# A graph layer on one core: second edge layer computed feature-major, attention logits as small matrix products, and the edge chunks grouped 28, 24, 20, 16, 10, 6

## The edit

In the second layer the product is turned: the weights are now the stationary operand and the whole octet (512 columns) the moving one, so that the result has features on the partitions. Its bias goes from a product of three bf16 parts to the bias operand of ScalarE's SiLU. The logits are no longer a multiplication and a sum on VectorE but four products of `e2` with a two-column `wa`, and ScalarE's tanh reads them from PSUM. `e2` is turned back by four transposes into the PSUM bank `turn_ps`, which it shares with the turned one-hot matrices, and the message is made from there, one tick later than before. In TensorE's tick the A products come first; the block numbers for the A products and for the sum by node are loaded together, 16 registers per tick instead of 8. The chunks are grouped 28, 24, 20, 16, 10, 6 instead of 24, 20, 18, 16, 14, 12, which gives 17, 15, 13, 11, 8, 6 octets instead of 15, 13, 12, 11, 10, 9, still 70. The preparation of the three-part bias on GpSimd and its way through HBM go away.

```diff
-    BINS = [24, 20, 18, 16, 14, 12]
+    BINS = [28, 24, 20, 16, 10, 6]
...
-        wa = sb("wa", [P, F])
+        wa = sb("wa", [2 * F, 2])
...
-        tile_bin = [sb(f"tile_bin{g}", [1, octets[g] * OCT], i16) for g in range(NBINS)]
+        tick_bins = sb("tick_bins", [1, TICKS + 1, 2, OCT], i16)
...
# ScalarE
             def silu2(k):
                 act.wait_ge(z2_made, k + 1)
                 if k >= 2:
-                    act.wait_ge(message_made, k - 1)
-                nc.scalar.activation(e2[k % 2][:, :, :].rearrange("p t f -> p (t f)"), z2_ps[:, :],
-                                     ACT.Silu).then_inc(e2_made, 1)
+                    act.wait_ge(e2_turned, k - 1)
+                nc.scalar.activation(e2[k % 2][:, :], z2_ps[:, :], ACT.Silu, bias=be2_col[:, :]).then_inc(e2_made, 1)
...
-                nc.scalar.activation(att[k % 2][:, :], logit[k % 2][:, :], ACT.Tanh,
+                nc.scalar.activation(att[k % 2][:, :], z2_ps[:, 0:OCT], ACT.Tanh,
                                      bias=ba_col[:, 1:2], scale=0.5).then_inc(att_made, 1)
...
                     silu1(k - 2)
+                if 0 <= k - 1 < NOCT:
+                    copy_turned(k - 1)
                 if 0 <= k - 3 < NOCT:
                     attention(k - 3)
-                if 0 <= k - 1 < NOCT:
-                    copy_turned(k - 1)
# VectorE
-            def weigh(k):
-                d = k % 2
-                dve.wait_ge(e2_made, k + 1)
-                nc.vector.tensor_tensor(ewa[d][:, :, :], e2[d][:, :, :],
-                                        wa[:, :].rearrange("p (t f) -> p t f", t=1).to_broadcast([P, OCT, F]),
-                                        ALU.mult).then_inc(ewa_made, 1)
-
-            def sum_logit(k):
-                d = k % 2
-                dve.wait_ge(ewa_made, k + 1)
-                nc.vector.tensor_reduce(logit[d][:, :], ewa[d][:, :, :], axis=AX.X, op=ALU.add).then_inc(logit_made, 1)
-
             def messages(k):
                 d = k % 2
                 dve.wait_ge(att_made, k + 1)
+                dve.wait_ge(e2_turned, k + 1)
                 if k >= 2:
                     dve.wait_ge(added, k - 1)
                 nc.vector.scalar_tensor_tensor(message[d][:, :, :],
                                                att[d][:, :].rearrange("p (t a) -> p t a", a=1).to_broadcast([P, OCT, F]),
-                                               1.0, e2[d][:, :, :], ALU.add, ALU.mult).then_inc(message_made, 1)
+                                               1.0, turn_ps[:, :].rearrange("p (t f) -> p t f", f=F),
+                                               ALU.add, ALU.mult).then_inc(message_made, 1)
...
                 if k < NOCT:
                     node_numbers(k)
-                if 0 <= k - 3 < NOCT:
-                    weigh(k - 3)
-                    sum_logit(k - 3)
+                if 0 <= k - 4 < NOCT:
+                    messages(k - 4)
                 if k < NOCT:
                     which_node(k)
-                if 0 <= k - 3 < NOCT:
-                    messages(k - 3)
# TensorE
             def turn_one_hots(k):
                 pe.wait_ge(of_node_made, k + 1)
+                if k >= 3:
+                    pe.wait_ge(message_made, k - 2)
...
             def load_bins(k):
-                g, o = bin_of_octet[k], k - first_octet[bin_of_octet[k]]
-                if o == 0:
-                    pe.wait_ge(map_made, g + 1)
-                _, bins_of[k] = nc.values_load_multi_w_load_instructions(
-                    tile_bin[g][0:1, o * OCT:(o + 1) * OCT], [pe.engine], min_val=0, max_val=(NB - 1) * F,
+                for g in range(NBINS):
+                    if k == first_octet[g] + 1:
+                        pe.wait_ge(map_made, g + 1)
+                _, bins = nc.values_load_multi_w_load_instructions(
+                    tick_bins[0:1, k, :, :].rearrange("p a t -> p (a t)"), [pe.engine], min_val=0, max_val=(NB - 1) * F,
...
+                bins_of["A"], bins_of["sum"] = bins[0:OCT], bins[OCT:2 * OCT]
...
             def second_layer(k):
                 pe.wait_ge(e1_made, k + 1)
                 if k:
-                    pe.wait_ge(e2_made, k)
-                nc.tensor.matmul(z2_ps[:, :], ones_bf[0:PARTS, :], be2_rows[:, :], start=True, stop=False)
+                    pe.wait_ge(att_made, k)
+                nc.tensor.matmul(z2_ps[:, :], we2[:, :], e1[k % 2][:, :], start=True, stop=True).then_inc(z2_made, 1)
+
+            def logits(k):
+                pe.wait_ge(e2_made, k + 1)
                 for q in range(OCT // 2):
-                    last = nc.tensor.matmul(z2_ps[:, q * P:(q + 1) * P], e1[k % 2][:, q * P:(q + 1) * P], we2[:, :],
-                                            start=False, stop=(q == OCT // 2 - 1))
-                last.then_inc(z2_made, 1)
+                    last = nc.tensor.matmul(z2_ps[:, 2 * q:2 * q + 2], e2[k % 2][:, q * P:(q + 1) * P], wa[:, :],
+                                            start=True, stop=True)
+                last.then_inc(logit_made, 1)
+
+            def turn_e2(k):
+                pe.wait_ge(of_edge_made, min(k + 3, NOCT))
+                if k:
+                    pe.wait_ge(message_made, k)
+                for q in range(OCT // 2):
+                    last = nc.tensor.transpose(turn_ps[:, q * P:(q + 1) * P], e2[k % 2][:, q * P:(q + 1) * P], ident[:, :])
+                last.then_inc(e2_turned, 1)
...
+                if 0 <= k - 2 < NOCT:
+                    a_products(k - 2)
                 if 0 <= k - 3 < NOCT:
                     second_layer(k - 3)
-                    if 0 <= k - 2 < NOCT:
-                        a_addresses(k - 2)
-                elif 0 <= k - 2 < NOCT:
-                    a_addresses(k - 2)
-                if 0 <= k - 2 < NOCT:
-                    a_products(k - 2)
-                if 0 <= k - 4 < NOCT:
-                    add_by_node(k - 4)
+                if k >= 1:
+                    load_bins(k)
                 if 0 <= k - 2 < NOCT:
                     turn_z1(k - 2)
                 if 0 <= k - 1 < NOCT:
                     turn_one_hots(k - 1)
-                    load_bins(k - 1)
+                if 0 <= k - 3 < NOCT:
+                    logits(k - 3)
+                if 0 <= k - 1 < NOCT:
+                    a_addresses(k - 1)
+                if 0 <= k - 4 < NOCT:
+                    add_by_node(k - 4)
+                if 0 <= k - 3 < NOCT:
+                    turn_e2(k - 3)
```

More of the change, by code:

```diff
@@ L121, in graph_layer @@
         window_rows = dram("window_rows", [EXTRA, FW], bf16)
-        be2_dram = dram("be2_dram", [PARTS, OCT * F], bf16)
         binned = [dram(f"binned{g}", [octets[g] * OCT * P, FW]) for g in range(NBINS)]
@@ L144, in graph_layer @@
         we2 = sb("we2", [2 * F, 2 * F])
-        be2_row = sb("be2_row", [1, 2, F])
-        be2_parts = sb("be2_parts", [1, PARTS, OCT, F], bf16)
-        be2_rows = sb("be2_rows", [PARTS, OCT * F], bf16)
+        be2_col = sb("be2_col", [2 * F, 1])
         wn1 = sb("wn1", [2 * F, 2, 2 * F])
@@ L238, in graph_layer @@
         e1 = [sb(f"e1_{s}", [P, OCT * F]) for s in range(2)]
-        e2 = [sb(f"e2_{s}", [P, OCT, F]) for s in range(2)]
-        ewa = [sb(f"ewa{s}", [P, OCT, F]) for s in range(2)]
-        logit = [sb(f"logit{s}", [P, OCT]) for s in range(2)]
+        e2 = [sb(f"e2_{s}", [2 * F, OCT // 2 * P]) for s in range(2)]
         att = [sb(f"att{s}", [P, OCT]) for s in range(2)]
@@ L280, in graph_layer @@
         weights_in = sem("weights_in")
[L281 to L284, removed]
         x_in = sem("x_in")
@@ L366, in graph_layer @@
         e2_made = sem("e2_made")
-        ewa_made = sem("ewa_made")
+        e2_turned = sem("e2_turned")
         logit_made = sem("logit_made")
@@ L386, in graph_layer @@
         result_out = sem("result_out")
-        LOADED_W = 16 * 15
+        LOADED_W = 16 * 18
         CONSTS = 9
@@ L461, in _ @@
                          edge_attr[FULL * CH:EDGES, :].rearrange("(c e) k -> c e k", c=1)).then_inc(attr_in, 16)
-            sp.wait_ge(weights_zeroed, 3)
+            sp.wait_ge(weights_zeroed, 4)
             for k in range(2):
@@ L471, in _ @@
                 sp.dma_start(be1_col[own, :], be1.rearrange("(f a) -> f a", a=1)).then_inc(weights_in, 16)
-            sp.dma_start(wa[:, :], Wa.rearrange("f a -> a f").to_broadcast([P, F])).then_inc(weights_in, 16)
+                sp.dma_start(be2_col[own, :], be2.rearrange("(f a) -> f a", a=1)).then_inc(weights_in, 16)
+                sp.dma_start(wa[own, k:k + 1], Wa[:, :]).then_inc(weights_in, 16)
             sp.dma_start(ba_col[:, 0:1], ba.rearrange("(a f) -> a f", a=1).to_broadcast([P, 1])).then_inc(weights_in, 16)
@@ L484, in _ @@
             sp.dma_start(window_rows.rearrange("(a q) f -> a q f", a=1), w_extra[:, :, :]).then_inc(w_rows_out, 16)
-            sp.wait_ge(be2_parts_made, 1)
-            sp.dma_start(be2_dram.rearrange("(a k) f -> a k f", a=1),
```

(30 more changed lines are left out.)

## What the kernel has to compute

```python
h = jnp.maximum(_layernorm(x, axis=-1), 0.0)
row, col = src, dst
radial  = jnp.sum(edge_attr ** 2, axis=1, keepdims=True)
edge_in = jnp.concatenate([h[row], h[col], radial], axis=1)
e   = silu(edge_in @ We1 + be1)
e   = silu(e @ We2 + be2)                    # 64 -> 64, for every edge
att = sigmoid(e @ Wa + ba)                   # 64 -> 1, for every edge
e   = e * att
agg = segment_sum(e, row, num_segments=3125)
out = x + silu(concat([h, agg], axis=1) @ Wn1 + bn1) @ Wn2 + bn2
```

## Baseline

| what | before |
|---|---|
| time, median of 3 runs | 713.88 us (713.48 to 716.71) |
| profiled execution, its own time | 714.69 us |
| span in the profile | 712.9 us |
| TensorE matmul busy | 466.4 us (65%) |
| VectorE busy | 458.3 us (64%) |
| GpSimd busy | 440.8 us (62%) |
| ScalarE busy | 230.2 us (32%) |
| granted TensorE clock, mean | 0.937 of full |
| share of GpSimd's scatter (L674) in the chain that ended last | 51% |

### One profiled run, no edit

The page is one execution under the profiler, slowest core; times in us unless marked ns, Lnnn a source line. Parts: engine busy times, 40 slices in busy tenths (PEclk is TensorE's granted clock), DMA queues, the critical chain, the costliest instruction groups (busy, mean ns, idle before and its releaser), DMA issues.

```text
span 712.9 us, 18923 instructions
## 1 busy us (share of the span) xinstructions
PE 466.4 (65%) x6522; PEld 376.6 (53%) x6523; DVE 458.3 (64%) x1036; ACT 230.2 (32%) x430; POOL 440.8 (62%) x467
## 2 busy tenths in 40 slices
PE   0463375554127876857777767876877787777765
PEld 0423333322116765746666656765767676666654
DVE  5873566664013678558776588674787878777771
ACT  2221110001013344334443344343344444444432
POOL 6302567777777777777777777777777777700000
PEclk9999999999999999889999989898799999999988
DMA  5731758774344334233344244433344322021001
GB/s 157 254 104 39 243 172 255 221 219 83 74 115 101 86 103 108 74 104 100 95 108 88 59 125 104 104 81 105 84 100 110 89 73 71 28 91 47 2 1 46
DMA packets 65747, 75.28 MB, mean 106 GB/s; under 512 B 26173, under 2 KB 40011, under 8 KB 65648
## 3 DMA queue, kind: packets, MB, share of 16 engines
q1 hardware_dynamic: 42565, 39.42, 24.0%
q10 hardware_dynamic: 9770, 20.70, 8.0%
q0 software_dynamic: 13312, 13.87, 6.0%
HBM read 38.24 MB, written 35.70 MB: 104 GB/s over the span
## 4 chain that ended last, share of the span: by engine, by line
POOL 51%; issue 20%; PE 12%; DVE 8%; DMA 4%; SPq 2%; ACT 2%; POOLq 0%; DVEq 0%; ACTq 0%
POOL binned L674 51%; PE z_ps L1275 2%; PE acc L1141 1%; PE za_ps L1258 1%; DMA b_table<-ab_parts 1%; DMA arena<-in_src_dram 1%; SPq L493 1%; PE za_ps L1266 1%; PE acc L1284 1%; DMA binned<-rows,row_of 1%; ACT e L764 1%; DMA back<-binned 1%; DVE bench L1034 1%; DVE bench L904 1%; DVE bench L888 1%
## 5 line engine op out<-in xcount | busy, mean ns | idle before, releaser
L674 POOL DMA_INDIRECT binned<-rows,row_of x416 | 424.1, 1019 | 174.6 <-issue 166.0
L1216 PE MATMUL p_ps<-window,onehot 122*128 122x65 bf16 x416 | 58.1, 210 | 115.0 <-issue 57.1
L750 ACT COPY rows<-p_ps 128x260 f32<-128x260 f32 x104 | 39.2, 377 | 242.6 <-DMA binned<-rows,row_of 130.8
L1216 PEld LDWEIGHTS p_ps<-window,onehot 122*128 122x128 bf16 x416 | 43.9, 107 | 129.3 <-issue 110.1
L1034 DVE TENSOR_TENSOR bench<-za_ps,back 128x512 f32<-128x512 f32 x70 | 48.3, 690 | 95.9 <-PE za_ps L1258 95.0
L1275 PE MATMUL z_ps<-we,e 128*128 128x128 f32 x560 | 90.7, 311 | 0.0
L1258 PE MATMUL za_ps<-ab_parts,bench 125*128 x1680 | 72.7, 207 | 23.7 <-ACT bench L777 14.2
L764 ACT ACTIVATE e<-za_ps,be_col 128x512 f32<-128x512 f32 x70 | 48.1, 688 | 114.8 <-PE za_ps L1266 114.6
L1275 PEld LDWEIGHTS z_ps<-we,e 128*128 128x128 f32 x560 | 76.0, 211 | 17.0 <-issue 17.0
L1258 PEld LDWEIGHTS za_ps<-ab_parts,bench 125*128 125x128 bf16 x1680 | 66.7, 107 | 33.7 <-issue 16.9
L1284 PE MATMUL acc<-message,bench 128*128 128x64 bf16 x560 | 68.3, 205 | 6.2 <-DVE message_low L1062 5.7
(11 more groups left out here) (190 smaller groups left out, 746.2 us busy)
## 6 DMA issues: line engine op xcount, KB each, us to landing
back<-binned SPq DMA_DIRECT2D x70, 260.0 KB
dst_bc<-dst_rows SPq DMA_DIRECT2D x104, 112.0 KB
binned<-rows,row_of POOLq DMA_INDIRECT x416
window<-b_table SPq DMA_DIRECT2D x104, 42.0 KB
binned<-zeros ACTq DMA_DIRECT2D x1, 3900.0 KB, 14.9
binned<-zeros ACTq DMA_DIRECT2D x1, 3380.0 KB, 13.5
binned<-zeros ACTq DMA_DIRECT2D x1, 3120.0 KB, 13.8
binned<-zeros ACTq DMA_DIRECT2D x1, 2860.0 KB
```

The lines of the kernel that those rows point to most:

```text
L674: nc.gpsimd.indirect_dma_start(out=binned[g][:, :], out_offset=bass.IndirectOffsetOnAxis(ap=row_of[g][:, t:t + 1], axis=0), in_=rows[c % R ...
L1216: nc.tensor.matmul(p_ps[:, j * FW:(j + 1) * FW], onehot[s][0:K1, edges], window[s][0:K1, HI * F:PF + 1], start=(j == 0), stop=False)
```

## Forecast, written ahead of the run

GpSimd's scatters were taken to bound the kernel to about 621 us, then TensorE's tick chain. About 72 us behind the last scatter instead of 70, and 5 to 8 us won on scatters, gave 707 us, between 692 and 724.

## Timing with the edit

The edit cost 32.6% of the run time.

| what | before | after |
|---|---|---|
| time, median | 713.68 us | 948.1 us (940.64 to 952.22) |
| ratio to before | | 1.326, 95% interval 1.317 to 1.336 |
| span in the profile | 712.9 us | 948.1 us |
| granted TensorE clock, mean | 0.937 | 0.820 |
| TensorE matmul busy, instructions | 466.4 us, 6522 | 627.4 us, 6879 |

The kernel is a third slower, and the row with the A products says where: from the first octet's to the last one's 673 us pass instead of 468 us. Before the first octet 23 us are added, after the last one 8 us.

A forecast was written before the change was run, and what follows sets the result against it.

The forecast's parts named there:

- the new tick: Cycle behind the last scatter: A products, VectorE's addition, node numbers, message steps, sums, start of turning back; 5.1 to 5.2 us.
- the way to the other side: Strongest way to a slower kernel: 16 register loads hold TensorE's sequencer; tick 5.8 us, 17 us more, about 724 us.
- the forecast gain of 0.5 to 0.6 us per tick: Tick behind the last scatter: A products first, second layer beside VectorE's addition, shortening the old 5.73 us.
- the 1.1 us of idle ahead of each second layer: TensorE idle in the kernel before, about 1.1 us per tick, cited with register loads holding its sequencer.
- The other terms of the tick: A products 0.86, addition 0.69, node numbers 0.15, three message steps of 0.72, 24 sums 0.85, turning back 0.45 us.
- The 5 to 8 us: On GpSimd: VectorE loses two of seven 0.69 us steps, so a fifth to a third of 24 us scatter excess goes.
- the sum had 72: Time behind the last scatter with the new groups: 25 x 5.1 + 28 - 84 = 72 us, against about 70 before.
- GpSimd's scatter as the bound up to its end: Up to about 621 us GpSimd sets the pace: 416 scatters of 1.02 us, about 0.3 us between them.

## Review

### Why the prediction was wrong

**The main cause of the 235 us is that TensorE loads 16 registers instead of 8 in its own instruction stream in every tick, the step of its pipeline that takes in one octet of 1024 edges.** With 8 registers per tick, all else left (the sum by node then uses the blocks of the A products), the changed kernel took 751.4 us instead of 948.1, 197 us less, and the kernel before, with 16 registers instead of 8, went from 718 to 895 us. So most of the loss comes from the number of registers and not from the new place of the load. With the block numbers loaded once per group instead of once per tick, the changed kernel took 728.2 us; its products stay in number and shape, the address arithmetic goes with the loads. The Trainium skill, "Runtime: NRT & Kernel Launch", section "Instruction fetch mechanics", gives about 200 ns per register for TENSOR_LOAD, "even for bulk", there with a view to register loads that the runtime adds. The kernel's own load costs nearly the same in these traces: eight more registers took 1.80 us, 0.23 us each.

**The cost has two parts.** One is the pause: behind the last scatter, at full clock, a tick was 4.97 us without loads, 5.84 us with 8 registers and 7.7 us with 16 (the last one in a kernel that issues the second layer three times under the load). The other is the clock: in the changed kernel the matrix unit stood still for 2.1 us in every tick ahead of the turning of `z1`, and its granted clock, which has the levels 2.4 and 1.2 GHz, averaged 0.82 of the upper one, so that 24 A products took 0.86 us in one row and 1.49 us in the next. With the pause filled by issuing the second layer three times, the load as long as before, the clock averaged 0.957 and the time was 877.6 us. So about 70 us of the 220 were due to the clock and about 150 to the load itself. The run with 8 registers agrees: of the 197 us by which it was faster, 70 x 1.80 = 126 us are pause, which leaves about 70 us for the clock. The Trainium skill, "TensorE: Matmul & The Clock Gate", Part 1, says that "the default state is throttled, and activity releases the throttle"; the run with the filled pause agrees, as useless activity alone raised the clock.

**The step that failed** is the new tick, estimated at 5.1 to 5.2 us. The sum held A products, VectorE's addition and message steps, sums and turning back, and no term for the register load. The load was named only as the way to the other side, and there 16 registers were sized at a tick of 5.8 us and 724 us in all. That is the tick that 8 registers give (5.84 us, against 5.7 us in the old order), so even with the load left at its old size the forecast gain of 0.5 to 0.6 us per tick was not there. With 16 registers 3.47 us passed from the second layer to the turning of `z1`, where 0.95 us pass without a load, and the knock-on to the clock was not considered. The tick came to 673 / 69 = 9.75 us on average, the chunks' products included.

The load of 8 registers, 1.8 us by the estimate of 0.23 us each, was in the trace before, but only in part as idle time, since TensorE still had transposes of 0.61 us in its queue while it loaded. The prediction took the 1.1 us of idle ahead of each second layer for the whole. But the profile puts that idle time down to ScalarE's SiLU, of which this is the row in the kernel before:

```profile
655.97 0.69 ACT L764 ACTIVATE e<-za_ps,be_col 128x512 f32<-128x512 f32 x1 [2.04 <-PE za_ps L1266]
```

This SiLU ended at 656.66 us, and the second layer began at 657.49 us, 0.8 us later.

**What held without the loads.** The other terms of the tick were near: 4.97 us were measured against 5.1 to 5.2. Over five such ticks TensorE was busy for 24.54 of 24.83 us, against 12.50 of 17.09 us over three ticks of the kernel before (both at full clock), so TensorE's own work fills this tick as well as the chain over VectorE that the sum followed. The 5 to 8 us that were to come from a VectorE with less to do are of the right size: in the kernel without the loads and with the old groups the scatters took 417.8 instead of 424.1 us together and ran 6 us shorter from first to last. That the smaller load of VectorE is the reason was not isolated. That kernel's 708.8 us are near the forecast of 707, but by luck: it leaves out loads that the kernel before has, and it has the old groups. From the 751.4 us with 8 registers and the 19 us of the grouping, an estimate for the new order with 8 registers and the old groups is 732 us, slower than the kernel before.

**The grouping was mis-sized too.** It was taken to cost 2 us behind the last scatter. With the old groups the changed kernel took 928.7 us instead of 948.1, and without the loads 708.8 us instead of 728.2: it costs 19 us in both. Without the loads, 90 us passed from the last scatter to the last sum by node with the new groups (615.9 to 706.2), where the sum had 72, and 72 us with the old ones (613.9 to 685.8). Two terms of the sum were too small. With the new groups the last 25 octets took (693.75 - 561.30) / 24 = 5.5 us each instead of 5.1, the stops at the head of each group and the products of chunks included, which is 10 us. And some 36 us went to filling and emptying the pipeline instead of 28.

**The bound moved.** The forecast took GpSimd's scatter as the bound up to its end. At ticks of 9.75 us it is not: GpSimd waited 181.5 us for ScalarE's copies of chunks that TensorE had not made yet, and the last scatter was issued at 779.7 instead of 621.3 us.

### What to carry to other kernels

A register load in TensorE's instruction stream is work on that engine, 0.23 us per register here, though no view counts it as busy. Idle time put down to "issue" right behind such an instruction is its visible part (145.9 us of the 220 that the loads cost here), and the whole of it must go into the sum before its place or size is changed. When a pause is added to TensorE's tick, price it twice, by its length and by what the products around it take at the lower clock; a group that occurs in the trace at both speeds gives that number, as the 24 A products did here with 0.86 and 1.49 us. A grouping that suits a shorter tick should be tried apart from the change that is to shorten the tick.

### What was not expected of the hardware

Eight more registers per tick, 1.8 us, cost 177 us in one kernel and 197 us in the other over 70 ticks, 2.5 to 2.8 us each. And a kernel became 70 us faster by 140 more full-width products, since they kept the granted clock at 0.957 instead of 0.82.
